# Attention scores: mask and running minimum of the negated scores in one DVE instruction a head, subtracted as the exponential's bias

### What is the reference?

```python
q = (x @ Wq + bq).reshape(b, n, H, HD)
k = (x @ Wk + bk).reshape(b, n, H, HD)
v = (x @ Wv + bv).reshape(b, n, H, HD)
scores = jnp.einsum('bqhd,bkhd->bhqk', q, k) / jnp.sqrt(jnp.float32(HD))
scores = scores + (1.0 - adj)[None, None, :, :] * -1000000000.0
attn = jax.nn.softmax(scores, axis=-1)
out = jnp.einsum('bhqk,bkhd->bqhd', attn, v).reshape(b, n, d)
return out @ Wo + bo
...
h = jnp.maximum(_layernorm(x, axis=-1), 0.0)
x = x + _L1_gnn_ref(h, adj, ...)
```

### Which lines change?

DVE's masking of half a graph and the reduction to the row maximum become four instructions, one a head. Each adds the mask to the scores in PSUM, multiplies by -scale, writes the result, and keeps the minimum of each row. The constant of the mask is enlarged by the square root of 32, since it is now added ahead of the scaling. GpSimd's subtraction of the maximum is gone, with its two semaphores. ScalarE's exponential of half a graph becomes four, one a head, with scale -1 and the row's minimum as its bias.

```diff
--- before.py
+++ after.py
@@ -31,6 +31,7 @@
 HEAD = FEATURES // HEADS
 LN_EPS = 1e-5
 MASKED = -1e9
+FAR = 3e38
 LEAK = 0.2
 STEPS = 3
 
@@ -140,7 +141,7 @@
             split_of(k.adjT[:, HI, :], k.adjT[:, LO, :], adj[:, 1, :])
 
             step(dve.tensor_scalar(k.mask_bias[:, 0, :], adj[:, 0, :], -1.0, 1.0, ALU.mult, ALU.add))
-            step(dve.tensor_scalar(k.mask_bias[:, 0, :], k.mask_bias[:, 0, :], MASKED, None, ALU.mult))
+            step(dve.tensor_scalar(k.mask_bias[:, 0, :], k.mask_bias[:, 0, :], MASKED * float(HEAD) ** 0.5, None, ALU.mult))
 
             dve.wait_ge(gat_in, 16)
             for v in range(2):
@@ -593,7 +594,7 @@
 
         score = [sb(f"score{j}", [P, HEADS, NODES]) for j in range(2)]
         prob = [sb(f"prob{j}", [P, HEADS, NODES]) for j in range(2)]
-        row_max = sb("row_max", [P, 2, HEADS, 1])
+        row_min = sb("row_min", [P, 2, HEADS])
         probT = sb("probT", [P, 2, HEADS, NODES], F16)
         inv_sum = sb("inv_sum", [P, HEADS, 1])
         mixed = [sb(f"mixed{j}", [P, HEADS, HEAD]) for j in range(2)]
@@ -627,8 +628,6 @@
         k_stacked = [sem(f"att_k_stacked{j}") for j in range(2)]
         scores_ready = sem("att_scores_ready")
         masked = sem("att_masked")
-        max_ready = sem("att_max_ready")
-        shifted = sem("att_shifted")
         prob_ready = sem("att_prob_ready")
         prob_turned = sem("att_prob_turned")
         probT_hi = sem("att_probT_hi")
@@ -735,14 +734,11 @@
                     if h == 0 and there_is(newest(now, b, 2)):
                         dve.wait_ge(prob_ready, (n - 1) * 2)
                     dve.wait_ge(scores_ready, n * 2 + (h + 1))
-                    dve.scalar_tensor_tensor(score[b % 2][:, half(h), :], score_ps[:, half(h), :], scale,
-                                             k.mask_bias[:].broadcast_to([P, 4, NODES]), ALU.mult,
-                                             ALU.add).then_inc(masked, 1)
-
-                def maximum(h):
-                    dve.wait_ge(masked, n * 2 + (h + 1))
-                    dve.reduce_max(row_max[:, b % 2, half(h), 0], score[b % 2][:, half(h), :],
-                                   AX).then_inc(max_ready, 1)
+                    settle(dve, s)
+                    for i in range(4 * h, 4 * h + 4):
+                        last = dve.tensor_tensor_reduce(score[b % 2][:, i, :], score_ps[:, i, :], k.mask_bias[:, 0, :],
+                                                        -scale, FAR, ALU.add, ALU.min, row_min[:, b % 2, i:i + 1])
+                    last.then_inc(masked, 1)
 
                 if turning is not None:
                     for h in range(2):
@@ -763,8 +759,6 @@
                                                  ALU.subtract).then_inc(hT_lo, 1)
                 if n is not None:
                     masked_scores(1)
-                    maximum(0)
-                    maximum(1)
                 n = newest(now, b, 2)
                 if n is not None:
 
@@ -792,12 +786,6 @@
                     xn = k.x[:, bass.ds(n, 1), :].rearrange("p a f -> p (a f)")
                     pool.tensor_tensor(xn, xn, out_copy[b % 2][:], ALU.add).then_inc(x_ready, 1)
                 for h in range(2):
-                    n = newest(now, b, 0)
-                    if n is not None:
-                        pool.wait_ge(max_ready, n * 2 + (h + 1))
-                        pool.tensor_tensor(score[b % 2][:, half(h), :], score[b % 2][:, half(h), :],
-                                           row_max[:, b % 2, half(h), :].broadcast_to([P, 4, NODES]),
-                                           ALU.subtract).then_inc(shifted, 1)
                     if front is None:
                         continue
                     f, part = front
@@ -871,11 +859,13 @@
                 for h in range(2):
                     n = newest(now, b, 1)
                     if n is not None:
-                        act.wait_ge(shifted, n * 2 + (h + 1))
+                        act.wait_ge(masked, n * 2 + (h + 1))
                         if there_is(newest(now, b, 3)):
                             act.wait_ge(prob_turned, (n - 1) * 2)
-                        act.activation(prob[(b - 1) % 2][:, half(h), :], score[(b - 1) % 2][:, half(h), :],
-                                       ACT.Exp).then_inc(prob_ready, 1)
+                        for i in range(4 * h, 4 * h + 4):
+                            last = act.activation(prob[(b - 1) % 2][:, i, :], score[(b - 1) % 2][:, i, :], ACT.Exp,
+                                                  scale=-1.0, bias=row_min[:, (b - 1) % 2, i:i + 1])
+                        last.then_inc(prob_ready, 1)
                     n = newest(now, b, 3)
                     if n is not None and h == 0:
                         act.wait_ge(mixed_turned, n + 1)
```

### What did one profiled run look like?

One profiled execution on the slowest core, in us unless ns is written; L12 is line 12 of the kernel. 1 busy time (PEld: TensorE's weight loads), 2 busy tenths in 40 slices (PEclk: granted clock), 3 DMA queues, 4 the chain that ended last, 5 costly groups with the idle time before them and its releaser, 6 DMA issues. The chain is left out here.

```text
span 1487.4 us, 30065 instructions
## 1 busy us (share of the span) xinstructions
PE 1266.8 (85%) x10150; PEld 803.0 (54%) x10150; DVE 1138.7 (77%) x2198; ACT 893.5 (60%) x1611; POOL 694.8 (47%) x747
## 2 busy tenths in 40 slices
PE   0776774688989989859999999999999999999476
PEld 0555652467767676644454555545455555554465
DVE  6788984398898988876776777778676777865897
ACT  1676763688888888744545545454544545454574
POOL 3365765689999999842212121221212122110585
PEclk9998997899999999979999999999999999999799
DMA  4420000323223232201211212121211111120022
GB/s 143 132 71 0 0 1 1 75 66 76 66 61 78 58 76 62 67 6 38 43 33 40 38 34 42 28 42 28 42 32 39 36 34 37 34 41 17 29 99 99
DMA packets 156457, 72.29 MB, mean 49 GB/s; under 512 B 111472, under 2 KB 156272, under 8 KB 156400
## 3 DMA queue, kind: packets, MB, share of 16 engines
q1 hardware_dynamic: 156400, 71.56, 20.2%
HBM read 12.79 MB, written 8.39 MB: 14 GB/s over the span
## 5 line engine op out<-in xcount | busy, mean ns | idle before, releaser
L60 PE MATMUL gru_gate_ps<-gru_aT,w_split 128*128 128x512 f16 x1152 | 256.5, 379 | 0.0
L60 PEld LDWEIGHTS gru_gate_ps<-gru_aT,w_split 128*128 128x128 f16 x1152 | 112.7, 98 | 135.9
L1242 POOL TENSOR_TENSOR gru_hT<-gru_h,gru_hT 128x512 f16<-128x512 f32 x64 | 73.9, 1155 | 239.0 <-ACT gru_hT L1285 239.0
L1316 ACT ACTIVATE gru_new<-gru_mix_ps,bias_h 128x512 f32<-128x512 f32 x96 | 66.0, 687 | 194.9 <-PE gru_mix_ps L60 194.9
L1188 DVE SCALAR_TENSOR_TENSOR gru_r<-gru_r,gru_h 128x512 f32<-128x512 f32 x96 | 68.2, 711 | 111.6 <-ACT gru_r L1292 111.6
L798 POOL TENSOR_TENSOR att_score<-att_score,att_row_max 128x512 f32<-128x512 f32 x128 | 133.1, 1042 | 41.8 <-DVE att_row_max L744 41.7
L1249 POOL TENSOR_TENSOR gru_h<-gru_hT 128x512 f32<-128x512 f16 x32 | 44.4, 1408 | 217.1 <-DMA gru_hT<-gru_rows 217.1
L60 PE MATMUL gru_gate_ps<-gru_hT,w_split 128*128 128x512 f16 x576 | 133.0, 381 | 0.5 <-DMA gru_hT<-gru_rows 0.5
L60 PE MATMUL gru_mix_ps<-gru_aT,w_split 128*128 128x512 f16 x576 | 132.1, 379 | 0.0
L60 PE MATMUL gru_mix_ps<-gru_rh,w_split 128*128 128x512 f16 x576 | 132.1, 379 | 0.0
L1168 DVE SCALAR_TENSOR_TENSOR gru_new<-gru_z,gru_new 128x512 f32<-128x512 f32 x96 | 66.1, 688 | 78.8 <-ACT gru_new L1316 78.8
(11 more groups left out here) (158 smaller groups left out, 3023.3 us busy)
## 6 DMA issues: line engine op xcount, KB each, us to landing
att_stack_q<-att_qT SPq DMA_DIRECT2D x192, 64.0 KB, 2.0
att_stack_k<-att_kT SPq DMA_DIRECT2D x192, 64.0 KB, 2.0
x_res<-in_x SPq DMA_DIRECT2D x16, 512.0 KB, 3.6
out<-x_res SPq DMA_DIRECT2D x16, 512.0 KB, 2.9
raw_weights<-in_weights SPq DMA_DIRECT2D x1, 3328.0 KB, 15.1
gru_rows<-gru_hT SPq DMA_TRANSPOSE x128, 2.4
gru_hT<-gru_rows SPq DMA_TRANSPOSE x64, 2.4
rows<-in_rows SPq DMA_DIRECT2D x1, 512.0 KB, 4.2
```

The costliest lines, as they stand in the source:

```text
L60: last = pe.matmul(out, stationary(a, c), moving(b, c), start=start and c == 0 and n == 0, stop=stop and c == chunks - 1 and n == len(PART ...
L1242: pool.tensor_tensor(s.st.hT[:, LO, c, :], s.st.h[(s.t + 1) % 2][:, c, :], s.st.hT[:, HI, c, :], ALU.subtract).then_inc(h_lo, 1)
L1316: act.activation(new[:, c, :], mix_ps[:, c, :], ACT.Tanh, scale=0.5 ** s.t, bias=k.bias_h[:, c:c + 1]).then_inc(new_ready, 1)
```

### What were the times without the change?

| | us |
|---|---|
| time, median of 3 runs | 1494.02 (1491.87 to 1495.24) |
| the profiled execution, its time | 1489.17 |
| its span in the trace | 1487.4 |
| PE busy in the span | 1266.8 (85%) |
| DVE busy | 1138.7 (77%) |
| ACT busy | 893.5 (60%) |
| POOL busy | 694.8 (47%) |

### What did the forecast say?

No single bound before, with four attention engines nearly full; ACT becomes the bound at about 6.1 us a graph. Period 6.2 to 6.5 instead of 5.8 us adds 25 to 45 us over 64 graphs: 1526 us, range 1498 to 1562.

### Faster or slower?

Slower: a run takes 1.7% more time than it did.

The changed kernel takes 1518.57 us (median; 1517.27 to 1519.42) against 1492.94 us of the kernel before: a ratio of 1.0169, 95% interval 1.0151 to 1.0187. It is slower by 26 us.

The account below looks back on a forecast made before the run.

Parts of the forecast that it names:

- ScalarE was to gain 0.7 to 1.6 us of work a graph: Attention exponentials: eight short for two long add 0.7 to 1.6 us a graph, likeliest 1.0; ACT at about 6.1 us bounds.
- The period was to become 6.2 to 6.5 us instead of 5.8: Attention stage: time per graph rises to 6.2 to 6.5 us from 5.8, costing 25 to 45 us over 64 graphs.
- The DVE was to win 0.4 us a graph at most: Attention masking and maxima: 2.7 us a graph become eight instructions of 2.3 us; nothing won if each minimum costs 50 ns.
- GpSimd was called the fullest engine: Attention shifts: POOL, busy 38.07 of 40 us, loses 2.1 us a graph, falls to about 3.4 and stops mattering.
- The strongest way to the other side: Attention: short exponentials near 110 ns, ACT gains only 0.3 us, period 5.5 us, 1476 us; faster by over 0.2%: chance 0.13.

### Why was the prediction right about the sum, and where a step missed?

**The main cause.** ScalarE's exponential of a graph, two instructions of 128x512, became eight of 128x128 with a bias operand. It holds ScalarE for 2.34 us instead of 1.1 (from start to start), and makes it the only full engine of the attention stage: busy 98% of the stretch from 310 to 590 us (275.24 of 280 us) where it was 87%. The kernel before with that split alone took 1532.02 us against 1490.86. The changed kernel with the split alone taken back (two exponentials, no subtraction) took 1469.25 us instead of 1518.57.

**ScalarE was to gain 0.7 to 1.6 us of work a graph, likeliest 1.0, and become the bound.** Right: it is 1.17 us by the busy time of the whole run (968.6 less 893.5 us, over 64 graphs) and 1.24 by the distances of starts. The prediction priced the short exponential at 305 ns from the slope of long ones, 0.87 ns a column, and left the bias read and the overlap of neighbours without a size of their own. Measured: 0.20 us from start to start without the bias, 0.29 with it. The read adds 0.09 us, and the overlap takes as much off (387 ns long, 292 from start to start). That 305 came so near is in part luck, two terms that cancel. With the eight exponentials kept but their bias left out the kernel took 1490.34 us, with two long ones 1469.25; so of the 49 us between the changed kernel and the latter the bias read is 28 and the number of instructions the other 21.

**The period was to become 6.2 to 6.5 us instead of 5.8, which gave 25 to 45 us and 1526 us.** The period is 6.19 us and the time 1518.57 us, inside the range of 1498 to 1562. The 5.8 is 366.2 us over 63 distances, and over 64 graphs it is 5.72; the growth is then 0.47 us, within the 0.4 to 0.7 forecast. ScalarE's work grew by 75 us and the stage by only 29.7, as ScalarE's idle time paid the rest: 0.74 us a graph before and 0.11 after, the low end of what the prediction left standing (6.2 to 6.5 less 6.1).

**The DVE was to win 0.4 us a graph at most, and nothing if the running minimum cost 50 ns.** This step missed. The price was taken from the duration of the nearest 128x128 row, 293 ns; the instructions start 0.21 us apart, and the read of the minimum, 83 ns, runs beside the next one. DVE fell from 2.4 to 1.7 us a graph for this work, a gain of 0.7 and not of 0.4 at most. That is not a side matter: with DVE's part alone, GpSimd's shift and the long exponentials kept, the kernel took 1470.49 us, 20 us less than before.

**GpSimd was called the fullest engine; its 2.1 us less a graph and the shorter route were what could make the kernel faster.** The load was read rightly (38.07 of 40 us) and its meaning wrongly. GpSimd waited 17.4 of 280 us for the row maximum; with DVE faster that wait fell to 3.6 us and its busy share rose to 98% with the same work, at a shorter period. Taking the shift away on top of it brought 1.2 us (1470.49 to 1469.25), which is within the spread of the runs. Near 5.4 us a graph other waits hold the pipeline; ScalarE waits for the turned output of PE (22.6 us of 280 with DVE's part alone). What GpSimd's relief would bring without the DVE's part was not run. Which loop of the pipeline ends last there was not separated.

**The strongest way to the other side** was short exponentials at nearly their bare 110 ns of columns, which cost ScalarE only 0.3 us more, 1476 us in all. Its working does not come out: eight times 110 ns is 0.9 us, less than the 1.3 of the two long ones. Even without the bias read the short ones start 0.20 us apart and ScalarE's load grows by 0.48 us a graph (924.0 less 893.5 us, over 64), and the time is then 1490.34 us, level with the kernel before. With two long exponentials and nothing subtracted it is 1469.25 us. So the mechanism of that side existed, but the split does not come at that price.

**A clock of PE as the cause** can be left out: the granted clock was 0.98 from 310 to 590 us in the changed kernel against 1.00, that is 2.4 GHz nearly throughout in both, while ScalarE had under 5 us of idle time left in 280.

### What carries over to other kernels?

A saving on one engine that is paid by splitting an instruction of another has to be summed on the engine that pays: here 128 instructions of 128x512 became 512 of 128x128 with a bias operand, and each kept 0.09 us of fixed distance beside its columns (0.20 us from start to start, 128 columns of about 0.87 ns being 0.11) and 0.09 more for the bias. Where four engines are each busy nine tenths, the fullest of them is not for that reason the bound; look at what ends its waits. The useful half of this change was the fusion on DVE, and it pays when the subtraction stays on GpSimd, where it was, and the exponentials stay long: 1470.49 us. The 1469.25 us of the kernel with two exponentials is no better offer, for its softmax subtracts nothing.

### What did the runs show of the hardware?

- The accumulating DVE instruction on 128x128 (PSUM and SBUF in, SBUF out) takes 285 ns and starts every 0.21 us; the profile shows the read of its accumulator as an instruction of 83 ns that starts with the next one. Whether the same instruction without the minimum would follow sooner, no run shows.
- A bias operand of one number a partition costs an exponential 0.09 us, with zeros in it as with minima: a column of zeros in the kernel before gave a shortest duration of 384 ns, the minima 387, no operand 294, and four with either operand took 1.17 us to the next start, four without it 0.81.
- On a nearly full ScalarE durations rose without a change in pace: the cast of probT had a mean of 609 ns before and 656 in the changed kernel from 310 to 590 us, while a pair of them took 0.99 us to the next start before (446.22 to 447.21) and 0.96 after (443.35 to 444.31). The mean of a row is then no price.
